# Masked chunk attention in two layers: where VectorE builds the key-mask scores of the next block

**Trace summary.** One profiled execution on the slowest core, in us unless ns is written; L12 is line 12 of the kernel. 1 busy time (PEld: TensorE's weight loads), 2 busy tenths in 40 slices (PEclk: granted clock), 3 DMA queues, 4 the chain that ended last, 5 costly groups with the idle time before them and its releaser, 6 DMA issues.

```text
span 2067.0 us, 103914 instructions
## 1 busy us (share of the span) xinstructions
PE 2009.6 (97%) x44544; PEld 1729.7 (84%) x44544; DVE 1563.5 (76%) x1997; ACT 1371.7 (66%) x1855; POOL 1443.3 (70%) x745
## 2 busy tenths in 40 slices
PE   6899999999999999999999999999999999999994
PEld 5788888888888888888888888888888888888883
DVE  4667777877777877777777777777778778777776
ACT  4556666666676676676676676666666666766765
POOL 4566677676677677677676776776767776776764
PEclk9999999999999999999999999999999999999997
DMA  3233333333333343342343333333333333323423
GB/s 115 66 94 91 81 94 107 96 114 97 105 114 92 106 119 87 107 124 86 105 121 91 104 117 96 104 112 91 114 105 97 114 96 106 115 89 109 120 75 128
DMA packets 246424, 212.21 MB, mean 103 GB/s; under 512 B 48768, under 2 KB 180352, under 8 KB 246400
## 3 DMA queue, kind: packets, MB, share of 16 engines
q1 hardware_dynamic: 246400, 211.88, 35.2%
HBM read 111.16 MB, written 33.55 MB: 70 GB/s over the span
## 4 chain that ended last, share of the span: by engine, by line
PE 88%; POOL 3%; DVE 3%; issue 3%; ACT 1%; DMA 0%; POOLq 0%; DVEq 0%; ACTq 0%; SPq 0%
PE scores L286 32%; PE proj L286 32%; PE scores L350 9%; PE att L391 8%; PE att L369 4%; PE proj L369 3%; POOL res L839 1%; POOL soft L822 1%; DVE total L643 1%; POOL soft L816 1%; ACT soft L488 1%; DVE stats L669 0%; DVE o_lo L618 0%; POOL rstd L848 0%; ACT res L505 0%
## 5 line engine op out<-in xcount | busy, mean ns | idle before, releaser
L816 POOL TENSOR_TENSOR soft<-soft,top 128x1024 f32<-128x1024 f32 x256 | 488.2, 1907 | 410.5 <-DVE top L639 410.5
L822 POOL TENSOR_TENSOR soft<-soft,inv_total 128x1024 f32<-128x1024 f32 x256 | 488.4, 1908 | 130.0 <-DVE inv_total L647 129.9
L631 DVE TENSOR_TENSOR soft<-scores,key_neg 128x1024 f32<-128x1024 f32 x256 | 312.3, 1220 | 190.6 <-PE scores L350 153.7
L643 DVE TENSOR_REDUCE total<-soft 128x16 f32<-128x1024 f32 x256 | 312.3, 1220 | 66.2 <-ACT soft L488 58.9
L286 PE MATMUL proj<-ctx_hi,w_in_lo 128*128 128x512 f32 x1024 | 336.8, 410 | 10.7 <-DVE w_in_lo L728 10.7
L484 ACT ACTIVATE softT<-att 128x1024 f32<-128x1024 f32 x128 | 131.2, 1025 | 295.6 <-PE att L369 295.6
L286 PE MATMUL proj<-ctx_lo,w_in_hi 128*128 128x512 f32 x1024 | 322.5, 396 | 1.5 <-issue 1.5
L286 PE MATMUL proj<-ctx_hi,w_in_hi 128*128 128x512 f32 x1024 | 322.8, 396 | 0.0
L639 DVE TENSOR_REDUCE top<-soft 128x16 f32<-128x1024 f32 x256 | 312.4, 1220 | 8.8
L488 ACT ACTIVATE soft<-soft 128x1024 f32<-128x1024 f32 x256 | 270.6, 1057 | 51.6 <-POOL soft L816 49.2
L499 ACT ACTIVATE o_hi<-att,bias_in 128x512 fp32r<-128x512 f32 x254 | 161.0, 685 | 211.8 <-PE att L391 211.8
(11 more groups left out here) (56 smaller groups left out, 3441.4 us busy)
## 6 DMA issues: line engine op xcount, KB each, us to landing
v<-v_new SPq DMA_DIRECT2D x512, 128.0 KB, 2.5
ctx_raw<-ctx_dram SPq DMA_DIRECT2D x64, 512.0 KB, 5.4
mask<-mask_dram SPq DMA_DIRECT2D x128, 256.0 KB, 3.4
x_raw<-x_dram SPq DMA_DIRECT2D x64, 512.0 KB, 4.0
out_dram<-res SPq DMA_DIRECT2D x64, 512.0 KB, 2.7
key_mask<-mask_dram SPq DMA_DIRECT2D x128, 64.0 KB, 2.7
res<-w_in_t_dram SPq DMA_DIRECT2D x2, 768.0 KB, 5.8
res<-w_out_t_dram SPq DMA_DIRECT2D x2, 256.0 KB, 4.8
```

The lines of the kernel that those rows point to most:

```text
L631: nc.vector.tensor_tensor(soft[l][:, hf].rearrange("p r c g k -> p r (c g k)"), scores[:, :, hf * cols:(hf + 1) * cols], key_neg[:, hf].re ...
L643: nc.vector.reduce_sum(total[:, l, hf, :], per_softmax(soft[l][:, hf]), AX.X).then_inc(totalled, 1)
L816: nc.gpsimd.tensor_tensor(per_softmax(soft[l][:, hf]), per_softmax(soft[l][:, hf]), top[:, l, hf, :].unsqueeze(2).to_broadcast([P, SOFTMAX ...
L822: nc.gpsimd.tensor_tensor(per_softmax(soft[l][:, hf]), per_softmax(soft[l][:, hf]), inv_total[:, l, hf, :].unsqueeze(2).to_broadcast([P, S ...
```

**Timings so far.**

| quantity | before |
|---|---|
| time, median of 3 runs | 2069.11 us (2068.19 to 2069.13) |
| profiled execution, its own time | 2069.09 us |
| span of its core | 2067.0 us |
| TensorE matmul busy | 2009.6 us (97%) |
| TensorE weight load busy | 1729.7 us (84%) |
| VectorE busy | 1563.5 us (76%) |
| GpSimd busy | 1443.3 us (70%) |
| ScalarE busy | 1371.7 us (66%) |
| granted TensorE clock, mean | 0.991 of full speed |
| chain that ended last: PE / POOL / DVE / issue | 88% / 3% / 3% / 3% |

**Computes.**

```python
def layer(x, ctx, mask, W_in, b_in, W_out, b_out):
    q, k, v = projections of ctx by the thirds of W_in, plus b_in
    scores = einsum('bnqhd,bnkhd->bnhqk', q, k) / sqrt(32)       # per chunk of 64
    scores = scores + where(mask_of_key > 0, 0.0, -1e9)
    attn = softmax(scores, axis=-1)
    out = einsum('bnhqk,bnkhd->bnqhd', attn, v)
    out = ((out @ W_out.T + b_out).transpose) * mask + x
    mu, var = mean and variance of out over time, per channel
    return (out - mu) * rsqrt(var + 1e-5)
```

**Change tried.** In the second unit of a block, VectorE now builds the next block's `key_neg` right behind the second half's maximum, with both readers of the present `key_neg` done. Before, it did so as the last work of the block. The operation, its wait for the mask's DMA and the wait at the block's end stay.

```diff
@@ dve_block @@
                     for hf in range(HALVES):
                         mask_scores(u, l, hf)
                         maxima(u, l, hf)
+                    if l == 1 and exists(i + 1, BLOCKS):
+
+                        make_key_neg(i + 1)
                     if exists(u - 2, UNITS):
                         store_o_lo(u - 2, l, 0)
                     sums(u, l, 0)
...
                     if l == 1 and norm0:
                         dve.wait_ge(res1_added, r - LAG + 1)
                         statistics(1, r - LAG, b)
-                    if l == 1 and exists(i + 1, BLOCKS):
-                        make_key_neg(i + 1)
                 if exists(i + 1, BLOCKS):
                     dve.wait_ge(key_neg_ready, i + 2)
```

**Effect.** The kernel needs nearly the same time, 0.35% less.

| quantity | before | after |
|---|---|---|
| time, median of 7 runs each | 2069.11 us (2068.19 to 2070.70) | 2062.11 us (2059.37 to 2064.49) |
| ratio, 95% interval | | 0.9965 (0.9953 to 0.9976) |
| span of the profiled execution | 2067.0 us | 2060.2 us |
| PE / DVE / ACT / POOL busy, us | 2009.6 / 1563.5 / 1371.7 / 1443.3 | 2007.0 / 1563.2 / 1363.1 / 1450.7 |

The account below looks back on a forecast made before the run. The prediction took TensorE to bound the kernel; about 0.5 us regained at each of 15 batch boundaries, 7.5 us, led to a forecast of 2062.0 us, range 2058.8 (all 15 losses gone) to 2066.5 (a third).

Parts of the forecast that it names:

- Each boundary loses 0.67 us, about 10 us in all: Between batch elements, TensorE's stretch takes 31.81 us against 31.14 inside one; the 15 boundaries lose about 10 us.
- The aggregation comes 0.5 us earlier: At the 15 batch boundaries, VectorE's aggregation starts about 0.5 us earlier, and the next mask addition follows at the same distance.
- TensorE gets back 0.5 us, 15 times, 7.5 us: At each of 15 batch boundaries, TensorE regains about 0.5 of its lost 0.67 us, 7.5 us in all.
- The operation's 0.41 us and its hop: The change takes the 0.41 us operation and the hop from it to its waiter out of VectorE's block end.
- The 45 inner blocks, with 31.8 us of waits for the mask scores, give nothing: In 45 blocks the next mask addition waited 31.8 us in all; none counted, as TensorE has no wait there.
- In its new place it fits the gap: In its new place, the 0.41 us operation fills the first sum's 0.47 us idle time, waiting for the exponential.
- The feared delay of every block by 0.41 us: If the gap fails, the second unit's softmax, late by 0.41 us in all 63 blocks, delays TensorE: about 2095 us.

**Why the prediction was right, and where its terms were off.**

The forecast was 2062.0 us in a range of 2058.8 to 2066.5; the kernel took 2062.11, down from 2069.11. The mechanism was right; that the number came within 0.1 us is in part luck, as the terms below show. Nor do the forecast's own terms give its numbers exactly: 7.5 us off 2069.11 are 2061.6, all of a loss of 10 us gone is 2059.1, and a third of it gone is 2065.8.

**The main cause.** VectorE ended each block with the operation that builds the next mask scores and with a wait for that operation. At the 15 boundaries between batch elements, the aggregation of the statistics stood behind that wait, then the next block's softmax behind the aggregation, then TensorE behind the softmax. With the operation moved, the aggregation starts 1.43 instead of 2.03 us behind the last statistics, and TensorE's first unit of a batch element takes 15.65 instead of 16.24 us. That this is the cause was shown, not only argued: with an equal, waited-for operation put back at the block's end and all else left as changed, the 2.03 us, the 16.24 us and the time of before (2070.09 us, ratio 0.9996 with 0.9987 to 1.0005) came back. In the profiled executions, over 112 units in a row (about 186 to 1935 us), the change gained 6.65 us and the operation put back cost 5.7; the rest of that kernel's total lies at the start and the end, where TensorE's granted clock was lower for some microseconds.

**"Each boundary loses 0.67 us, about 10 us in all": right for all but the first and the last.** Thirteen of the boundaries show 0.67 to 0.71 us over an ordinary unit of 15.56; the first shows 0.13 and the last 0.42. The sum over 15 is about 9.5 us.

**"The aggregation comes 0.5 us earlier": a little short.** It is 0.60, and the mask addition follows by 0.60. The estimate let the aggregation start 0.3 us behind the point where the operation used to begin; it starts 0.23 behind it (1.43 less 1.20, the distance from the last statistics to the operation before).

**"TensorE gets back 0.5 us, 15 times, 7.5 us": close, from two errors that cancel.** The 15 first units of batch elements got back 8.2 us in all. Ordinary units took 15.572 us on average, 15.560 before: over the 98 of them among 112 units 1.1 us was given back, and the start and the end of the program make up the rest of the span's 6.8. Why ordinary units are slower by 0.1% stays open. The early place alone is not it: with the equal operation added at the block's end, and `key_neg` still early, they took 15.556 us.

**"The operation's 0.41 us and its hop": the two were not told apart, and the hop is nearly all.** With an equal operation at the block's end that nobody waits for, the aggregation came only 0.10 us later than without one, and the kernel took 2063.68 us (ratio to before 0.9969, 0.9957 to 0.9981). So 0.50 of the 0.60 us was the wait and 0.10 the operation. The Trainium skill, page "VectorE: DVE Perf Modes", section "The DRAIN you can't avoid", measured eight chained copies at the same time with a semaphore behind each as with one at the end; its section "Rules for kernel authors" advises to keep down the number of operations rather than of semaphores. Here the next operation also waits for the semaphore, and that wait was the larger part: from the start of the operation to the start of the next one the trace shows 0.82 us when the next waits for it and 0.33 us when it does not. With the block written out, so that no loop's end lies between, the waiting one shows 0.66 us.

**"The 45 inner blocks, with 31.8 us of waits for the mask scores, give nothing": right.** This was the trap of the profile: the larger wait lay off the path. With the operation early only in the boundary blocks the kernel took 2063.81 us (ratio 0.9971, 0.9960 to 0.9981); with it early in all blocks but these, 2067.51 us (0.9990, 0.9981 to 0.9999), and the first unit of a batch element stayed at 16.22 us. The 3.7 us between these two totals understate the boundaries' part: over the 112 units it is 5.4 us, and near the end the former kernel lost 1.7 us while TensorE's granted clock was 0.60 instead of 1.00. Ordinary units took 15.56 to 15.57 us in every kernel of the case.

**"In its new place it fits the gap": right.** The idle 0.47 us in front of the first sum took it up, and the sum starts 5.99 us behind the first mask addition of its unit, before and after. The feared delay of every block by 0.41 us, and with it 2095 us, did not come.

Through all six kernels (before, after and the four variants told above) the first unit of a batch element follows the distance from the last statistics to the next mask addition one for one: 2.87, 2.96, 3.01, 3.43 and, in two kernels, 3.47 us go with 15.65, 15.73, 15.80, 16.22 and 16.24 us. At 2.87 us some 0.09 us of the loss is left.

**What to carry to other kernels.**

Price a moved operation at the places where its wait lies on the chain that ended last: 15 waits of 0.4 us were worth 7 us here, 45 waits of 0.7 us next to nothing. A wait of an engine for its own last operation can cost several times what the operation costs (here 0.50 against 0.10 us); an operation without a waiter, put where the engine waits for something else anyway, was almost free. When a block is taken out of a loop to test a cause, measure the gap again, since the loop's end seems to have been part of it: the idle time behind the wait was 0.25 us instead of 0.41 with the block written out. And compare two kernels over the stretch in which the cause acts, with TensorE's granted clock beside it: the clock alone moved the totals here by about 2 us at the start and at the end.

**What the runs showed of the hardware.**

GpSimd's subtraction of the maxima grew in the changed kernel. Two rows of GpSimd's timeline of the changed kernel, the unit's first and second half:

```profile
1046.34 1.91 POOL L817 TENSOR_TENSOR soft<-soft,top 128x1024 f32<-128x1024 f32 x1 [1.74 <-DVE top L639]
1048.73 2.02 POOL L817 TENSOR_TENSOR soft<-soft,top 128x1024 f32<-128x1024 f32 x1 [0.48 <-DVE top L639]
```

The second half starts while VectorE builds `key_neg` (1048.56 to 1048.98) and takes 0.11 us more; before the change none of the 256 took over 1.912 us. The sum grew from 488.2 to 495.2 us, 0.11 us for each of 63 placements. With `key_neg` early in 15 blocks, 15 of the 256 took over 1.93 us, and with it early in 48 blocks, 48. The delay does not reach GpSimd's division: its halves start 7.58 and 9.80 us behind the unit's first mask addition before, 7.58 and 9.81 us after. The Trainium skill, page "GPSIMD Engine Reference", section "Specifications", says that GpSimd shares its SBUF interfaces with VectorE and contends with VectorE instructions that run in a two-port mode or read two SBUF inputs; the trace agrees, with 2.02 against 1.91 us. `key_neg` moves 512 columns in 0.41 us, the mask addition 1024 in 1.22 us, so the former runs at the faster rate.
